# Loading the second half of x first on ScalarE's queue, and normalising the first half before the second half's statistics

## What was changed

The load of the second half of `x` moves from third to first place on ScalarE's queue, so `first` and `shift` are issued one place later. VectorE normalises the first half before it takes the second half's statistics. Everything else, TensorE's and ScalarE's order among it, stays.

```diff
         @block.scalar
         def _(act):
+            act.dma_start(x[:, TH:NT], ins["x"][HT:TOK].rearrange("(t p) d -> p t d", p=P)).then_inc(s_x[1], 16)
             act.dma_start(first[:], ins["first"]).then_inc(s_first, 16)
             act.dma_start(shift[:], ins["shift"]).then_inc(s_shift, 16)
-            act.dma_start(x[:, TH:NT], ins["x"][HT:TOK].rearrange("(t p) d -> p t d", p=P)).then_inc(s_x[1], 16)
             act.dma_start(rest[:], ins["rest"]).then_inc(s_rest, 16)
...
-            for h in range(HALVES):
-                statistics(0, h)
-            for h in range(HALVES):
-                normalize(0, h)
+            statistics(0, 0)
+            normalize(0, 0)
+            statistics(0, 1)
+            normalize(0, 1)
             dve.wait_ge(s_first, 16)
             ffn(0)
```

## The program it belongs to

```python
def _layernorm(x, eps=1e-05):
    m = jnp.mean(x, axis=-1, keepdims=True)
    v = jnp.var(x, axis=-1, keepdims=True)
    return (x - m) / jnp.sqrt(v + eps)

def _L0_ffn_ref(x, Wc, bc, W1, b1, W2, b2):      # groups g of 32 tokens, 32 experts x 4 sets
    logits = jnp.einsum('bntd,des->bntes', grouped, Wc) + bc + tie
    perm = (logits == jnp.max(logits, axis=-3, keepdims=True))
    permuted = jnp.einsum('bntd,bntes->bnesd', grouped, perm)
    inner = jax.nn.relu(jnp.einsum('bnesd,esdf->bnesf', permuted, W1) + b1)
    result_permuted = jnp.einsum('bnesf,esdf->bnesd', inner, W2) + b2
    return jnp.einsum('bnesd,bntes->bntd', result_permuted, perm)

x = x + 0.5 * _L0_ffn_ref(_layernorm(x), ...)
x = x + _L0_attn_ref(_layernorm(x), ...)         # 4 branches: every 4th token, 16 heads of 16
x = x + 0.5 * _L0_ffn_ref(_layernorm(x), ...)
```

## Baseline

| what | value |
|---|---|
| time, median of 3 runs | 141.85 us (141.28 to 143.86) |
| profiled execution, its own time | 142.77 us |
| span of its slowest core, and of all cores | 141.0 us; 136.1 to 141.0 us |
| busy on that core: TensorE, VectorE, ScalarE, GpSimd | 116.5, 73.3, 35.4, 4.6 us |
| chain of waits, shares: TensorE, VectorE, issue, ScalarE, DMA | 62%, 16%, 9%, 7%, 4% |
| issued on ScalarE's queue: first, shift, second half of x, rest | 0.72, 1.19, 1.81, 2.23 us |
| issued on SyncE's queue: first half of x, first piece of expert weights | 0.72, 4.79 us |
| statistics of the first half begin (released by the load of x) | 4.99 us |
| TensorE: the 13 products on zeros; first transposes | 1.30 to 7.03 us; 8.45 us |

### One profiled run, no edit

One profiled execution on the slowest core, in us unless ns is written; L12 is line 12 of the kernel. 1 busy time (PEld: TensorE's weight loads), 2 busy tenths in 40 slices (PEclk: granted clock), 3 DMA queues, 4 the chain that ended last, 5 costly groups with the idle time before them and its releaser, 6 DMA issues.

```text
span 141.0 us, 3704 instructions; the slowest of 8 cores (136.1 to 141.0 us)
## 1 busy us (share of the span) xinstructions
PE 116.5 (83%) x1668; PEld 79.1 (56%) x1674; DVE 73.3 (52%) x148; ACT 35.4 (25%) x76; POOL 4.6 (3%) x17
## 2 busy tenths in 40 slices
PE   6959985069589899999997999798788986698982
PEld 2236555054435624788986788686554666565620
DVE  0360443013455998097867545214386434279992
ACT  2230151011011033510060514756502153112010
POOL 6060000000000000000000000000000000000000
PEclk9995599856856999999999689999999999999998
DMA  2889999999988992000000000000000000000013
GB/s 73 178 155 310 318 328 337 329 337 260 221 194 248 223 389 87 5 2 0 0 5 0 5 0 0 5 2 0 5 0 0 0 0 5 5 5 5 0 37 112
DMA packets 8051, 14.74 MB, mean 105 GB/s; under 512 B 354, under 2 KB 1636, under 8 KB 8036
## 3 DMA queue, kind: packets, MB, share of 16 engines
q1 hardware_dynamic: 7472, 13.89, 34.0%
q10 hardware_dynamic: 564, 0.61, 2.0%
HBM read 13.98 MB, written 0.52 MB: 103 GB/s over the span
## 4 chain that ended last, share of the span: by engine, by line
PE 62%; DVE 16%; issue 9%; ACT 7%; DMA 4%; ACTq 1%; DVEq 0%
PE PS L582 8%; PE PS L561 8%; PE PS L676 4%; PE PS L494 4%; PE PS L652 4%; DVE back L381 4%; PE PS L628 4%; PE PS L519 4%; PE PS L691 4%; DMA x<-in_x 4%; PE PS L536 3%; DVE pool_b L376 3%; DVE mw L422 3%; PE PS L571 3%; PE PS L721 2%
## 5 line engine op out<-in xcount | busy, mean ns | idle before, releaser
L494 PE MATMUL PS<-idle 128*128 128x512 bf16 x60 | 19.5, 450 | 2.0 <-POOL idle L182 1.3
L561 PE MATMUL PS<-w,pool_a 128*32 128x64 f32 x512 | 11.1, 240 | 10.0 <-issue 8.2
L376 DVE STREAM_TRANSPOSE pool_b<-PS 128x512 f32<-128x512 f32 x16 | 15.6, 1047 | 6.6 <-PE PS L582 6.6
L561 PEld LDWEIGHTS PS<-w,pool_a 128*32 128x32 f32 x512 | 9.6, 147 | 12.2 <-issue 9.4
L422 DVE TENSOR_REDUCE mw<-PS 128x4 f32<-128x512 f32 x16 | 9.9, 684 | 4.8 <-PE PS L652 4.8
L494 PEld LDWEIGHTS PS<-idle 128*128 128x128 bf16 x66 | 6.5, 110 | 10.3 <-issue 6.2
L582 PE MATMUL PS<-w,hT 64*32 64x256 f32 x256 | 11.4, 475 | 1.0 <-issue 0.5
L274 ACT ACTIVATE pool_a<-PS 128x512 f32<-128x512 f32 x16 | 8.4, 601 | 14.9 <-PE PS L676 14.9
L369 DVE TENSOR_TENSOR back<-PS,b 128x256 f32<-128x256 f32 x8 | 3.4, 423 | 15.8 <-PE PS L561 15.8
L244 ACT ACTIVATE hT<-PS 128x256 f32<-128x256 f32 x8 | 3.1, 385 | 30.9 <-PE PS L571 30.9
L381 DVE STREAM_TRANSPOSE back<-pool_b 128x1024 f32<-128x1024 f32 x8 | 9.3, 1214 | 0.1
(11 more groups left out here) (74 smaller groups left out, 147.0 us busy)
## 6 DMA issues: line engine op xcount, KB each, us to landing
w<-in_w SPq DMA_DIRECT2D x8, 1024.0 KB, 17.0
wqkv<-in_wqkv SPq DMA_DIRECT2D x4, 768.0 KB, 7.0
wo<-in_wo SPq DMA_DIRECT2D x1, 1024.0 KB, 9.1
b<-in_b SPq DMA_DIRECT2D x1, 512.0 KB, 10.0
out<-x SPq DMA_DIRECT2D x4, 128.0 KB, 1.8
x<-in_x SPq DMA_DIRECT2D x1, 256.0 KB, 4.2
x<-in_x ACTq DMA_DIRECT2D x1, 256.0 KB, 5.0
first<-in_first ACTq DMA_DIRECT2D x1, 192.0 KB, 4.1
```

The source lines that it names most:

```text
L376: dve.transpose(by_octet[:, g, o], PS[:, 2 * (g % 2) + o].rearrange("p (q d s) -> p q d s", q=QD, d=DB)).then_inc(s_blocks, 1)
L494: pe.matmul(PS[:, bank], idle[:, 0:P], idle[:], start=True, stop=True)
L561: op = pe.matmul(PS[k * 32:(k + 1) * 32, HID[g % 2], at:at + XF], PT[:, c, :, :, xs].rearrange("p x n -> p (x n)"), w1[:, g * OQ + m, c, k ...
```

## Timing with the edit

Run time went up by 1.8%.

The change made the kernel slower: 144.26 us against 141.65 us, medians of six runs each; the ratio is 1.0175 with a 95% interval of 1.0107 to 1.0244. The profiled execution took 144.58 us, with a span of 142.8 us on its slowest core. That is core 6, as in the profile before, so the two pages can be laid side by side; the other cores had spans of 133.3 to 142.0 us.

A forecast was written before the change was run, and what follows sets the result against it. Bound by VectorE's chain to the last normalised tile: removing 0.88 us of idle time was offset by an exposed square root (9.55 against 9.6 us), later weights cost nothing, sum about zero: 141.7 us, between 139.2 and 143.6.

The forecast's parts named there:

- The weights start perhaps 1.3 us later, but they are not what TensorE waits for: Expert weights' loads on SyncE's queue: issued perhaps 1.3 us later, without holding up TensorE.
- the way to slower: Weights 1.3 us later prolong TensorE's 5.33 us wait equally, first half of x lands 0.3 us later: 143.5 us, chance 0.12.
- the stall of 5.33 us: TensorE's wait of 5.33 us, said to fall in the middle of a piece, where no wait stands.
- The sum on VectorE: VectorE's chain to the last normalised tile: ends at 9.55 us before, near 9.6 after, so about zero gain.
- The gain is spent on a square root that no longer hides: VectorE's normalisation: removing 0.88 us of idle time is offset by a square root no longer hidden under other work.
- The clock: TensorE's clock, 0.50 in the logits: if earlier transposes kept it up, logits and shift products give back about 2.7 us.
- The way to faster: Transposes spread earlier keep TensorE's clock up for logits and shift products, about 2.7 us back: 139.1 us, chance 0.18.

## Looking back

### Why the prediction was wrong

The forecast was no change, 141.7 us; the kernel took 144.26 us. The main cause, by the averages, is that the new load order also delays the expert weights, by a wait in another engine's queue: SyncE issues them when `first` has landed, and `first` now stands behind the second half of x. With nothing but that wait moved to a later load, the kernel before took 143.8 us on average instead of 142.0; with the wait moved to an earlier load, the changed kernel took 142.8 instead of 144.4; with the new loads and VectorE's old order the same step gave 141.7 instead of 142.8. That is 1.5 ± 0.4 us over the three. The second cause is VectorE's order, which alone took 142.8 instead of 142.0 us, and 1.2 ± 0.4 us over three such comparisons. Which of the two is the larger is not shown. Both sizes are averages over the runs; the ratio for the kernel before with only later weights, which comes from 3 of its 12 runs, was 1.0014 (0.9943 to 1.0086) and by itself shows no cost.

**"The weights start perhaps 1.3 us later, but they are not what TensorE waits for": the first half was right, the second is the step that failed.** On average over the cores the weights were issued at 6.2 instead of 4.66 us, 1.5 us later, and on the slowest core 2.2 us later. That they had slack was inferred from one core's stall, which falls where no wait on weights stands, and their delay was put at nothing. It cost 1.5 ± 0.4 us. In the three kernels with later weights (the changed one, its loads alone, and the kernel before with only that wait moved) the DMA engines moved 156 to 164 GB/s from 5 to 10 us, in the four with earlier ones 197 to 225, and on the slowest core after the change they stood idle for two microseconds. The two cores of a pair drift apart, by 3.7 to 4.8 us instead of 2.5 to 3.1, and the slower one is the time.

How this happens the profiles only suggest. On cores whose logits ran at a clock of 0.50 for at least a part, the stretch from the first layer's start to the first product back to tokens took 26.4 ± 0.4 us with later weights (12 cores of three kernels' profiles) and 25.3 ± 0.4 with earlier ones (21 cores of four); on cores whose logits ran at 1.00, which begin that layer at 16.7 to 18.5 us, it took 26.4 ± 0.5 (12 cores) and 27.5 ± 0.3 (11). So the late cores would pay and the early ones not, by differences of two standard errors. The slowest core itself does not show it: it came from 23.7 to 50.9 us after the change and from 22.1 to 49.3 before, the same 27.2 and 27.3 us.

The weights had been named as the way to slower, at 143.5 us with a small chance, by holding up the end of the stall of 5.33 us. The price, 1.3 us, was near the 1.5 that the runs gave, but on that core the stall only began later and was no longer (5.26 us), so the nearness is partly luck. What was wrong was to hold it for unlikely, and not to add it to the order's cost.

**The sum on VectorE, 9.55 us before against about 9.6 after for the last tile: right for the average core, wrong for the slowest.** Over eight cores that end went from 9.42 to 9.46 us. The length in the sum held too: from the landing of the first half to the last tile the new order took 4.45 us, predicted 9.6 - 4.99 = 4.6. What failed was the start, taken as 4.99 us, while the first half landed anywhere between 4.4 and 6.1 us on the eight cores before: on the core in question it was now 6.15, where the way to slower had allowed for 0.3 us, and on four other cores it came earlier than on any before, down to 3.87.

**"The gain is spent on a square root that no longer hides": right, and with the new loads it is a cost of its own.** The trace has it as two waits of 0.36 us. Where both halves land together, as they do with the new loads, the old order takes 3.57 us from landing to the last tile (with the new loads and the old order, core 3) and the new one 4.45. With the old order put back, the changed kernel's average time fell by 1.6 us. With the old loads the new order cost 0.8 ± 0.6 us, though the last tile ended there at 9.24 instead of 9.42 us on average, so a later last tile is not the whole of it. The profiles have another candidate: the logits ran at a clock of 1.00 on two cores before and on none with only the order changed, on five with only the new loads and on three with the whole change, on five and four with the weights earlier. That is one execution of each kernel, and no run isolates it.

**The clock: it stayed up, but not on the core that sets the time.** The way to faster came on cores 1, 2 and 4, where the logits took 1.99 us at 1.00; before the change cores 0 and 4 had it. On core 2 TensorE came to the first tiles without a wait and then waited 1.42 us for the second half's. On the slowest core it waited 2.11 us for the first tiles and 1.16 for the second half's; its logits took 3.78 us at 0.50, as before, and its shift products 2.07 instead of 1.73 us. In the three pairs in which one core kept the clock, the last tiles end 1.6 to 2.2 us apart, and the first layers begin 5.0 to 5.8 us apart. In all seven profiles together the cores with logits at 1.00 had spans of 136.0 ± 0.6 us with later weights and 136.7 ± 0.4 with earlier ones, the others 139.5 ± 0.7 and 138.6 ± 0.5. A gain on some cores is no gain in a time set by the others.

**What stays open.** How later weights reach the slow core is not settled. Waits that end with a weight's landing stand in the profiles of all three kernels with later weights, and on none of the 24 cores of the kernel before, of VectorE's order alone and of the changed kernel with its weights earlier; but the loads alone with earlier weights have two, of 0.52 and 1.08 us, the longest of all, 3.12 us, came with only the weights later, and every core that has one ended early or in the middle, with a span of 133.3 to 137.6 us. On the slowest core after the change there is none, and its idle time in the first layer stands as "issue", with no releaser. Nor does the profile show why the slower core of a pair should pay and the faster one not. The single sizes carry errors of 0.6 us and more.

### What to carry to other kernels

Before you reorder loads on one queue, look for whoever waits on the load that falls back, on other queues too: a small table was the gate of 8.5 MB of weights, and its falling back by one place cost about 1.5 us of 142. Look at all cores, not only at the slowest: here the average core ended its normalisation at the same time, its span rose by 0.9 us over all runs, and the time rose by 2.4, as two neighbours drew apart. And to work on the first piece before the second is ready can pay at most the second piece's lateness; if the same change removes that lateness, only the exposed waits remain. With the lateness left in, it did not pay here either: the order alone cost about 0.8 us.

### What the runs showed of the hardware

Neighbouring cores start unevenly. With the change, the one core of each pair moved 266 to 361 GB/s from 7 to 10 us and the other 20 to 77, and first statistics came 1.5 to 2.3 us apart within each pair. There the late cores were short of things to load. But before the change it was 329 to 373 GB/s and 156 to 167, with the DMA engines of the slower cores busy for 0.72 to 0.94 of the time. Why one core of a pair gets less is not shown. From 24 to 29 us the slowest core after the change moved 342 GB/s. The Trainium skill, page "HBM Reference", section "Specifications (TRN2)", says that the two cores of a domain share its bandwidth, about 358 GB/s each when both stream. The 342 GB/s agrees with it.

The stalls of "issue" in the experts come at fixed places: on every core of both profiles one stands after 112 recorded products of the first layer, and the next comes 127 products later, each with its weight load, so 254 instructions on. The instruction queue of the slowest core moved 0.21 MB in 13 packets, about 16 KB each. The Trainium skill, page "Advanced Engine Details and Errata", section "ISA Cache", gives a line of 16 KB as 256 instructions. The distance of 254 is near that. That these stalls are fetches of instructions held up by the weights' traffic is an inference: the first of them took 1.7 to 5.6 us in the profile before while weights were being loaded, at 315 to 339 GB/s between 10 and 29 us, and no run here took that traffic away.
